# Attention and mixture of experts on eight cores: load order, block order, and where VectorE collects

## What was changed

Four things. SyncE waits for the second of x's four loads before it issues the loads of bvrep and wv, and for the fourth before those of the third and fourth qk weights. The two last small blocks stand behind the four last large ones. The projection, residual and router work of query chunk 3 sits in earlier and more tightly packed steps of blocks 0 and 1, its bias additions are spread from block 1 to block 3, and the routing table steps begin and end earlier. And in each step VectorE collects ahead of the gate, and takes the row statistics behind it; those of block 1 are taken in the first two steps of block 3.

```diff
-       ("L", 8, 0), ("L", 9, 0), ("S", 6, 0), ("L", 10, 1), ("L", 11, 1), ("S", 7, 1)]
+       ("L", 8, 0), ("L", 9, 0), ("L", 10, 1), ("L", 11, 1), ("S", 6, 0), ("S", 7, 1)]
...
-GUESS = {0: 0, 1: 1, 2: 2, 3: 3, 8: 0, 10: 1, 12: 4, 15: 5, 18: 6, 21: 7}
+GUESS = {0: 0, 1: 1, 2: 2, 3: 3, 8: 0, 10: 1, 12: 4, 15: 5, 18: 6, 20: 7}
...
         if i == NB - 2:
-            at[m] = (i, 5), (i + 1, 4)
+            at[m] = (i + 1, 3), (i + 1, 4)
...
     for b in range(4):
-        units[g[0, 1 + b]] += [("pj", 3, b, 0), ("pj", 3, b, 1)]
-        units[g[0, 2 + b]].append(("rs", 3, b))
-    notes[g[0, 6]].append(("mom", 3, 0))
-    notes[g[0, 7]].append(("mom", 3, 1))
-    notes[g[1, 0]] += [("score", 3), ("cast", 3, 0)]
-    notes[g[1, 1]] += [("pick", 3, 0), ("cast", 3, 1)]
-    notes[g[1, 2]] += [("pick", 3, 1), ("cast", 3, 2)]
-    notes[g[1, 3]] += [("odds", 3), ("cast", 3, 3)]
-    units[g[1, 4]].append(("cr", 1))
-    notes[g[1, 4]].append(("share", 3))
-    units[g[1, 6]].append(("cw", 3))
-    for k in range(10):
-        notes[g[1 + (5 + k) // 8, (5 + k) % 8]].append(("route", 1, k))
-    for b in range(4):
-        units[g[1 + (7 + b) // 8, (7 + b) % 8]] += [("bi", 3, b, 0), ("bi", 3, b, 1)]
-    units[g[2, 4]].append(("oh", 1, 0))
-    units[g[2, 7]].append(("oh", 1, 1))
-    notes[g[2, 7]].append(("route", 1, 10))
-    notes[g[3, 0]].append(("route", 1, 11))
-    units[g[3, 1]].append(("gb", 1))
+        units[g[0, 1 + b // 2]] += [("pj", 3, b, 0), ("pj", 3, b, 1)]
+        units[g[0, 2 + b // 2]].append(("rs", 3, b))
+    notes[g[0, 4]].append(("mom", 3, 0))
+    notes[g[0, 5]].append(("mom", 3, 1))
+    notes[g[0, 6]] += [("score", 3), ("cast", 3, 0)]
+    notes[g[0, 7]] += [("pick", 3, 0), ("cast", 3, 1)]
+    notes[g[1, 0]] += [("pick", 3, 1), ("cast", 3, 2)]
+    notes[g[1, 1]] += [("odds", 3), ("cast", 3, 3)]
+    units[g[1, 2]].append(("cr", 1))
+    notes[g[1, 2]].append(("share", 3))
+    units[g[1, 4]].append(("cw", 3))
+    for k in range(9):
+        notes[g[1 + (3 + k) // 8, (3 + k) % 8]].append(("route", 1, k))
+    for b, at in enumerate(((1, 7), (2, 1), (2, 4), (3, 1))):
+        units[g[at]] += [("bi", 3, b, 0), ("bi", 3, b, 1)]
+    units[g[2, 2]].append(("oh", 1, 0))
+    units[g[2, 5]].append(("oh", 1, 1))
+    notes[g[2, 5]].append(("route", 1, 10))
+    notes[g[2, 6]].append(("route", 1, 11))
+    notes[g[2, 7]].append(("route", 1, 9))
+    units[g[3, 3]].append(("gb", 1))
+    for h in range(2):
+        notes[g[3, h]].append(("stats", 1, h))
...
             dve.scalar_tensor_tensor(y[:], P[dn_user[n]][:], pv[i % 2][h][:], rb[i % 2][h][:],
                                      ALU.mult, ALU.add).then_inc(S["dn_ev"], 1)
-            dve.wait_ge(S["dn_ev"], n + 1)
-            row_stats(y, (_halves(i - 1) if i % 2 else 0) + h, bmv)
+
+        def collected_stats(i, h):
+            dve.wait_ge(S["dn_ev"], first_half[i] + h + 1)
+            row_stats(yb[i % 4][h], (_halves(i - 1) if i % 2 else 0) + h, bmv)
...
-            if m and m[0] == "g":
-                if m[2] == 0:
-                    shares(m[1])
-                gate(*m[1:])
+            if m and m[0] == "g" and m[2] == 0:
+                shares(m[1])
             for x in notes[s]:
                 if x[0] == "collect":
                     collect(x[1], x[2])
+            if m and m[0] == "g":
+                gate(*m[1:])
+            for x in notes[s]:
+                if x[0] == "stats" or x[0] == "collect" and x[1] != 1:
+                    collected_stats(x[1], x[2])
...
         load_wq(1)
+        sp.wait_ge(S["d_xa1"], 16)
         sp.dma_start(out=bvrep[:], in_=bv_i).then_inc(S["d_bv"], 16)
         load_wv(0)
+        sp.wait_ge(S["d_xa3"], 16)
         load_wq(2)
         load_wq(3)
```

## What the kernel has to compute

```python
def _swiglu(h):
    gate = h[:, ::2]
    up = h[:, 1::2]
    return jnp.clip(gate, -7.0, 7.0) * jax.nn.sigmoid(1.702 * gate) * (jnp.clip(up, -7.0, 7.0) + 1.0)
...
qkv = jnp.einsum('btc,cd->btd', x, W_attn) + b_attn
...
att = jax.nn.softmax(jnp.where(causal, q @ k.T * scale, -inf))
y = att @ v
attn = jnp.einsum('btc,cd->btd', y, W_proj) + b_proj
...
x = _layernorm(x + attn)                      # 8 x 2048 x 1024
scores = h @ router_w.T + router_b
vals, idx = jax.lax.top_k(scores, TOP_K)      # TOP_K = 2
vals = jax.nn.softmax(vals, axis=-1)
for e in range(N_EXPERTS):                    # 8 experts, 1024 wide
    g = h @ gate_up_w[e].T + gate_up_b[e]
    a = _swiglu(g)
    oe = a @ down_w[e].T + down_b[e]
    out = out + oe * cw[:, e:e + 1]
x = _layernorm(x + out)
```

## The kernel as it stood

| | |
|---|---|
| time, 3 runs | 1158.32, 1182.4 and 1267.35 us, median 1182.4 us |
| profiled execution | 1162.47 us, span of its slowest core 1160.9 us |
| spans of the cores | 1134.8 to 1160.9 us |
| granted TensorE clock, mean by core | 0.94 to 0.95 |
| busy on the slowest core | PE 976.3 us (84%), ACT 642.5 us (55%), DVE 509.9 us (44%), POOL 334.4 us (29%) |
| chain that ended last | PE 54%, DVE 13%, issue 12%, ACT 10%, DMA 6% |

### One profiled run, no edit

How to read it: one execution, slowest core, us unless ns; L and a number is a source line. 1 busy time by engine, 2 the same in 40 slices (tenths; PEclk the granted TensorE clock), 3 DMA queues, 4 the chain that set the end, 5 groups by cost and what they waited for, 6 DMA issues and landing times.

```text
span 1160.9 us, 24222 instructions; the slowest of 8 cores (1134.8 to 1160.9 us)
## 1 busy us (share of the span) xinstructions
PE 976.3 (84%) x7808; PEld 568.1 (49%) x7808; DVE 509.9 (44%) x1386; ACT 642.5 (55%) x936; POOL 334.4 (29%) x395
## 2 busy tenths in 40 slices
PE   3998888889888998887786686988888988998994
PEld 1444444445444554444464454655455646575652
DVE  0122334313243323521467756554454654664655
ACT  1455456677688789795153234365354635474643
POOL 1111311122001210027021133353443444445433
PEclk9999899999999999897898888999898999999997
DMA  8566532562136021259777422386685747474032
GB/s 189 137 209 202 136 101 69 170 172 69 61 92 217 13 65 53 68 189 314 242 209 236 150 69 74 115 255 191 188 242 163 200 141 224 125 217 138 19 117 81
DMA packets 79049, 171.81 MB, mean 148 GB/s; under 512 B 28366, under 2 KB 32846, under 8 KB 77648
## 3 DMA queue, kind: packets, MB, share of 16 engines
q1 hardware_dynamic: 43728, 123.92, 34.3%
q0 software_dynamic: 34912, 46.25, 14.2%
q10 hardware_dynamic: 288, 0.07, 0.0%
HBM read 302.26 MB, written 54.02 MB: 307 GB/s over the span
## 4 chain that ended last, share of the span: by engine, by line
PE 54%; DVE 13%; issue 12%; ACT 10%; DMA 6%; another core or an unknown queue 3%; POOL 1%; DVEq 1%; ACTq 0%; POOLq 0%
PE pp L833 9%; PE pp L998 9%; PE pp L1020 9%; PE pp L787 6%; PE pp L842 5%; PE pp L809 5%; PE pp L883 5%; ACT attAB L1062 4%; PE pp L977 2%; DVE yb L1735 2%; DMA wd_s<-wd,ixW 2%; DMA xsl<-x_t 2%; DMA wgu_s<-wgu,ixW 1%; DVE gub L1717 1%
## 5 line engine op out<-in xcount | busy, mean ns | idle before, releaser
L1062 ACT ACTIVATE attAB<-pp,consts_s 128x1024 bf16<-128x1024 f32 (+1 forms) x320 | 305.0, 988 | 132.7 <-PE pp L787 131.3
L998 PE MATMUL pp<-xT,wgu_s 128*128 128x256 bf16 x2048 | 246.6, 279 | 18.5 <-issue 6.7
L998 PEld LDWEIGHTS pp<-xT,wgu_s 128*128 128x128 bf16 x2048 | 202.9, 100 | 55.5 <-issue 23.6
L1020 PE MATMUL pp<-wd_s,aT 128*128 128x512 bf16 x640 | 157.8, 402 | 39.5 <-DVE yb L1735 19.1
L1816 POOL TENSOR_SCALAR_AFFINE_SELECT attAB<-attAB 128x256 bf16<-128x256 bf16 x128 | 51.7, 406 | 392.0 <-ACT attAB L1062 391.7
L833 PE MATMUL pp<-xsl,wq 128*128 128x512 bf16 x512 | 138.9, 397 | 27.6 <-DMA xsl<-x_t 19.2
L809 PEld LDWEIGHTS pp<-vaug,attAB 128*128 128x128 bf16 x2176 | 102.4, 100 | 84.9 <-issue 46.3
L809 PE MATMUL pp<-vaug,attAB 128*128 128x65 bf16 x2176 | 122.5, 196 | 13.8 <-DVE ynb L1361 12.0
L787 PE MATMUL pp<-qT,kT 64*128 64x512 bf16 (+3 forms) x640 | 117.3, 362 | 18.1 <-ACT attAB L1062 16.9
L1020 PEld LDWEIGHTS pp<-wd_s,aT 128*128 128x128 bf16 x640 | 64.2, 102 | 121.2 <-issue 60.5
L1165 ACT ACTIVATE sgb<-pp,gb1s 128x256 bf16<-128x256 f32 x96 | 46.8, 487 | 114.4 <-PE pp L998 83.4
(11 more groups left out here) (248 smaller groups left out, 1159.2 us busy)
## 6 DMA issues: line engine op xcount, KB each, us to landing
wgu_s<-wgu SPq DMA_DIRECT2D x80, 512.0 KB
wd_s<-wd SPq DMA_DIRECT2D x40, 512.0 KB
wq<-wqk SPq DMA_DIRECT2D x64, 256.0 KB, 3.4
wv_s<-wv SPq DMA_DIRECT2D x8, 1024.0 KB, 5.0
xf<-x_t SPq DMA_DIRECT2D x32, 256.0 KB, 4.5
x1f<-x_n SPq DMA_DIRECT2D x16, 512.0 KB, 6.1
r_d<-x1f SPq DMA_DIRECT2D x16, 512.0 KB, 3.3
xb_d<-x1b SPq DMA_DIRECT2D x16, 256.0 KB
```

What stands on the lines that cost most here:

```text
L998: k = pe.matmul(bank(n % 3)[:, gu * w:(gu + 1) * w], wgu[s][half][:, at:at + 128], x[:, c * w:(c + 1) * w], start=(c == 0), stop=(c == NCH ...
L1020: k = pe.matmul(P[dn_user[n]][:, d * 512:(d + 1) * 512], aT[i % 2][:, hc * w + h * 128:hc * w + (h + 1) * 128], wds[s][:, hc * D + d * 512 ...
L1062: act.activation(attAB[n % NATT][:].rearrange("p (b t) -> p b t", t=512)[:, :, 0:w], P[n % 2][:].rearrange("p (b t) -> p b t", t=512)[:, : ...
```

## A guess before measuring

TensorE (84% busy) was taken to bound the kernel; 5 (start) + 17 (first four blocks) + 8 (later blocks) - 2 (last gather) = 28 us off the profiled 1162, about 1134 us, range 1112 to 1160.

## On the chip

The edit saved 1.3% of the run time.

The changed kernel took 1141.81, 1144.07 and 1145.59 us, the kernel before 1158.32 and 1159.15 us; the ratio is 0.987 (95% interval 0.983 to 0.991), some 15 us faster.

A forecast was written before the change was run, and what follows sets the result against it.

The forecast's parts named there:

- Loads of x 6 us earlier, I count 5: Start, TensorE's first projection: with other loads held back x lands about 6 us earlier; 5 us counted, as wv lands later.
- The 1 us set aside for a later wv: Start: wv lands nearer to its first use, so 5 us were counted of the 6 us by which x lands earlier.
- The first four blocks, 17 us: First four expert blocks: spreading work and collecting first removes half of 28 us of waits, 14 us, plus 3 us slow matmuls.
- The later blocks, 8 us: Later blocks, waits for gathered weights: six same-slot followings, not eight, and down gathers some 2 us sooner; 8 us gained.
- 2 us for this, for the last gather alone: Last block's down projection: its wd gather now stands behind the collection of the small block before it; 2 us lost.
- The way to the other side: Collections waiting for gathered sums or old output's store delay the gate, starving ScalarE and TensorE; 1 us in 40 collections, 1170 us.

## Afterwards

### Why the prediction was off

The prediction took 28 us off the profiled execution of the kernel before, 1162 us, and so came to 1134 us. Measured were 1144.07 us (median), some 15 us less than before, and 20.6 us less in the mean span of the cores. The direction was right and the size was not; that 1144 us lay inside the stated range, 1112 to 1160 us, is owed to its width. The shortfall lies in the expert blocks. Point by point:

**The main cause of the gain is the collection ahead of the gate.** (A collection is VectorE's instruction that empties a down projection's PSUM buffer; the gate is its elementwise work on the next piece of the hidden width.) Put alone into the kernel before, this order brought the mean span of the cores from 1146.6 to 1126.4 us, as much as the whole change (1126.0 us); undone alone in the changed kernel, nearly all was lost (1144.3 us). Most of it lies in blocks 0 to 3: 174.9 us with this edit alone against 189.2 us. The rest of the change nearly cancels: 6.8 us gained at the start, 5.9 us lost by the new block order. In blocks 0 to 3 `dn_buf` gives every down projection the same PSUM buffer, so the second half of a block can't start before the first half is collected. Before, that collection stood behind a gate that waited for the next chunk, for ScalarE and for what else VectorE had to do. These are rows of the timeline of core 1 around the second down projection of block 0, before (L1717 is the gate's first instruction, L1735 the collection):

```profile
600.08 0.29 DVE L1717 TENSOR_SCALAR gub<-gub 128x512 bf16<-128x512 bf16 x1 [0.56 <-ACT gub L1169]
...
601.21 1.28 DVE L1735 SCALAR_TENSOR_TENSOR yb<-pp,pv,rb 128x1024 f32<-128x1024 f32 x1
...
602.75 5.24 PE L1020 MATMUL pp<-wd_s,aT 128*128 128x512 bf16 x16 [3.48 <-DVE yb L1735]
```

and with this edit alone:

```profile
594.62 1.28 DVE L1735 SCALAR_TENSOR_TENSOR yb<-pp,pv,rb 128x1024 f32<-128x1024 f32 x1
595.82 0.28 DVE L1717 TENSOR_SCALAR gub<-gub 128x512 bf16<-128x512 bf16 x1
...
596.16 3.61 PE L1020 MATMUL pp<-wd_s,aT 128*128 128x512 bf16 x16 [2.39 <-DVE yb L1735]
```

From the end of a first half's down projection to its collection 7.6 us passed before and 5.6 us with collections first, from that of a second half 4.8 and 1.3 us (means of blocks 0 to 3 over the six cores whose traces have all down matmuls). What still stands ahead of the first on core 1 is router and routing work of the step before. TensorE's idle time in the stage fell from 50.1 to 40.6 us. Some 5 us of this are waits for collections, 18.8 and 13.8 us; the other half is spread over several waits, none of which changed by more than 1.5 us, and how these follow from the edit was not isolated. The same matmuls took 134.3 us in place of 139.2 us. The windows view of core 1, the slowest one before, over its own blocks 0 to 3 shows both, of before and then of this edit alone (window: us; busy us and instructions by engine; granted clock, DMA share, GB/s):

```profile
532.30:727.12 194.82, 142.43 (x1022) 95.44 (x1020) 114.51 (x336) 67.96 (x137) 49.65 (x50) 0.86 0.56 177
```

```profile
533.98:708.05 174.07, 135.11 (x1021) 93.39 (x1018) 113.82 (x336) 68.44 (x138) 50.92 (x51) 0.88 0.64 201
```

On this core the stage is some 21 us shorter, on the mean of the cores 14.3 us. The granted clock is 0.88 in place of 0.86 of full speed (2.4 GHz), on the mean of the cores 0.89 in place of 0.86, and TensorE's busy time for the same matmuls is lower with it, 135.11 us in place of 142.43 us. The Trainium skill's page "PSUM — Partial Sum Buffer", section "Summary: rules for kernel authors", asks for a different bank to be written while one is read, and for prompt evacuation: this kernel doesn't do the first in its early blocks, and the runs show what the second is worth there, 14.3 us. The Trainium skill's page "Perfetto Trace Analysis", section "Identifying Performance Opportunities", says that a gap that repeats can mean too little PSUM or SBUF for the next tile. The trace fits this: before, TensorE waited for a collection four times, 19.1 us in all on its slowest core, each time ahead of a down projection of the early blocks. No run here added a buffer.

**"Loads of x 6 us earlier, I count 5" was right.** Holding back the loads of wv, bvrep and later weights let TensorE's projection over the fourth part of x start at 15.76 us in place of 22.20, and the stage up to the first exponential is 6.8 us shorter on the mean of the cores. The 1 us set aside for a later wv was not needed: no wait for wv shows. The gain held until the end of attention.

**"The first four blocks, 17 us" was mis-sized and half wrongly founded.** The term was half of 28 us of waits, for collections and for residual sums, and 3 us of slow matmuls. The stage gave 12.7 us: 8.8 us less idle time of TensorE and 3.9 us less busy time. The step that failed is that spreading the projection, residual and routing work of the last query chunk would pay: with that work back in its old steps the stage took 176.3 us, with it in the new ones 176.5 us. It moved some 7 us from blocks 1 to 3 into block 0. The new places did shorten the waits for collections, from 13.7 to 6.0 us, but TensorE waited longer for the same work elsewhere: 11.7 us in place of 7.7 for the residual sums, and 5.0 us in place of 2.2 for a routing table. So of the two waits that were to shrink by half, the one for collections fell by two thirds (18.8 to 6.0 us) and the one for residual sums grew (8.6 to 11.7 us).

**"The later blocks, 8 us" is the term that failed.** From block 4 to the end the prediction had 8 us less 2 us; measured were 3.7 us gained in blocks 4 to 17 and 3.4 us lost behind them, 0.3 us in all. The term had two steps. The first, that earlier collections bring the gathers of down weights some 2 us sooner, had no effect that can be told: 3.7 us came in blocks 4 to 17, and kernels that do the same work there differ by as much. In the step where the gather waits, the collection could not come sooner. These are rows of VectorE's and GpSimd's timeline around one such gather, before:

```profile
790.34 0.69 DVE L1684 SCALAR_TENSOR_TENSOR ab<-gubw 128x512 bf16<-128x512 bf16 x1 [0.17 <-DVE gubw L1681]
790.95 1.28 DVE L1735 SCALAR_TENSOR_TENSOR yb<-pp,pv,rb 128x1024 f32<-128x1024 f32 x1
...
794.24 1.03 POOL L1858 DMA_INDIRECT wd_s<-wd,ixW  x1 [0.27 <-issue]
```

and after:

```profile
766.21 0.69 DVE L1687 SCALAR_TENSOR_TENSOR ab<-gubw 128x512 bf16<-128x512 bf16 x1 [0.17 <-DVE gubw L1684]
766.82 1.28 DVE L1738 SCALAR_TENSOR_TENSOR yb<-pp,pv,rb 128x1024 f32<-128x1024 f32 x1
...
770.11 1.03 POOL L1866 DMA_INDIRECT wd_s<-wd,ixW  x1 [0.27 <-issue]
```

The gate ahead of the collection belongs to the step before, so the edit doesn't reach it: both times the collection follows it at once, and the gather comes 3.29 us after the collection's start. Elsewhere in these blocks two PSUM buffers alternate, and TensorE shows no wait for a collection there on core 1.

The second step, that fewer small blocks (128 tokens) follow another block in their weight slot, six in place of eight, was true and worth 4.4 us: TensorE's idle time ahead of gate and up matmuls from block 18 on fell from 5.3 us (with the old order put back) to 0.9 us. But its idle time ahead of down projections rose from 4.8 to 14.0 us, and the new order cost 5.9 us in all (137.7 against 131.8 us). The prediction had 2 us for this, for the last gather alone. That wait grew to 8.2 us on every core, from 3.7 us with the old order put back. It was sized without what the change puts ahead of the last collection and the last copy of activations: the moments of two large blocks on VectorE (mean and spread of their rows, for the last layernorm), and the normalized rows of the first of them on ScalarE. The rest of the rise the prediction put at nothing. It stands ahead of the first down projections of blocks 19 and 20. In the new order the blocks from 18 to 21 are all large, and these two down projections start within another large block: they wait 2.6 and 1.8 us on the mean of the six cores for their block's last gate on VectorE. The old order has a small block there and no such wait. On core 1 of the changed kernel:

```profile
1044.29 3.61 PE L1023 MATMUL pp<-wd_s,aT 128*128 128x512 bf16 x16 [2.25 <-DVE aT L1724]
...
1068.93 3.61 PE L1023 MATMUL pp<-wd_s,aT 128*128 128x512 bf16 x16 [1.82 <-DVE aT L1724]
```

**The way to the other side** was a collection that waits for gathered sums or stored output and holds up the gate; by its own figures, 28 us less and 40 us more, it came to 1174 us and not to the 1170 us given. The waits are there. The source view of the collections, what their engine idled for ahead of them (us, times), before:

```profile
  DMA out<-yb,ixO: 9.7, 2
  remote: 8.0, 2
  PE pp L1020: 6.2, 5
  DMA rb<-r_d,ixX: 1.7, 1
```

and after:

```profile
  DMA rb<-r_d,ixX: 32.9, 7
  DMA out<-yb,ixO: 16.1, 3
  PE pp L1023: 3.9, 6
```

Ahead of its collections VectorE now idles 32.9 us for gathered sums, in place of 1.7 us. No cost of this shows: with the gate first from block 4 on, blocks 4 to 17 took 287.6 us, with collections first 285.5 us. VectorE is busy for 44% of the span.

**The base.** The 28 us were taken off a profiled execution of 1162.47 us, while the other executions of that kernel took 1158.32 and 1159.15 us. So the gain is 20.7 us between the two profiled executions and some 15 us between the medians; a part of the gap to 28 us is only this.

### What to carry to other kernels

Where two halves share one accumulation buffer, the instruction that empties it belongs ahead of everything on its engine that waits for later work; that was 14 us here, with one edit. Where two buffers alternate, the gain (3.3 us) was within the scatter. Moving work from a crowded stage into the one ahead pays only if the engines there have idle time that the work can use: count both stages. Before small tiles go last, follow each transfer and each copy of the last one back through the in-order queues, with the bookkeeping that the new place puts ahead of them, and look at what now stands side by side in front of them.

### What the runs showed of the hardware

A down projection that follows a wait can run slower by about a half: its 16 matmuls took 3.61 us after 2.39 us of waiting, but 5.24 us after 3.48 us, 5.30 us after 3.74 us, 5.27 us after 5.83 us and 4.97 us after 8.16 us. The granted clock over them says why: it is 1.00 over the first, and 0.68, 0.68, 0.68 and 0.72 over the others, so a part of each ran at the lower of the clock's two levels, 1.2 GHz in place of 2.4 GHz. In these rows a wait costs up to 1.7 us more than its length; the last down projection of the kernel before took 6.23 us after 3.52 us of waiting, at 0.57. Removing 9.5 us of idle time in blocks 0 to 3 made the stage 14.3 us shorter.

The slowest core's time scatters much more than the stages do: with collections first alone two executions took 1137.81 and 1147.99 us, while the mean start, attention and early stages of kernels with equal work agree within 2 to 3 us. To tell 5 us apart, stages over all cores were the better measure.
